# First loads issued by two queues, and every engine's order laid anew, in a decoder layer on eight cores

## The edit

Five of the first loads go from SyncE's queue to ScalarE's: the second copies of table and bucket matrix, the identity, and weights 0 and 1 (q and k, and v, of the first attention). On SyncE x[1] and ctx[0] come directly behind x[0]. VectorE waits for two semaphores instead of one before the tables are used.

```diff
 @block.sync
-            for r in BIAS_ROWS:
-                sp.dma_start(table_sb[r:r + BUCKETS, :], table).then_inc(sem("table_in"), 16)
-                sp.dma_start(bucket_sb[r:r + BUCKETS, :], c_bucket).then_inc(sem("table_in"), 16)
+            sp.dma_start(table_sb[0:BUCKETS, :], table).then_inc(sem("table_in"), 16)
+            sp.dma_start(bucket_sb[0:BUCKETS, :], c_bucket).then_inc(sem("table_in"), 16)
             sp.dma_start(xt[:, 0, :], x[0]).then_inc(sem("x0_in"), 16)
-            sp.dma_start(ident[:, :], c_ident).then_inc(sem("ident_in"), 16)
-            load_weight(0)
+            sp.dma_start(xt[:, 1, :], x[1]).then_inc(sem("x1_in"), 16)
+            sp.dma_start(ctxt[:, 0, :], ctx[0]).then_inc(sem("ctx0_in"), 16)
             for dst, src in ((parity, c_parity), (bprow, bp_a)):
                 sp.dma_start(dst[:], src).then_inc(sem("consts_in"), 16)
...
-            sp.dma_start(xt[:, 1, :], x[1]).then_inc(sem("x1_in"), 16)
-            load_weight(1)
-            sp.dma_start(ctxt[:, 0, :], ctx[0]).then_inc(sem("ctx0_in"), 16)
 @block.scalar
+            def load_weight(n):
+                s, w, src = ATTENTION_WEIGHTS[n]
+                nc.scalar.dma_start(raw[s, w][:, :, :], src.rearrange("(k p) n -> p k n", p=P)).then_inc(sem(f"in_{w}_{s}"), 16)
...
+            nc.scalar.dma_start(table_sb[P // 2:P // 2 + BUCKETS, :], table).then_inc(sem("table_in_low"), 16)
+            nc.scalar.dma_start(bucket_sb[P // 2:P // 2 + BUCKETS, :], c_bucket).then_inc(sem("table_in_low"), 16)
+            nc.scalar.dma_start(ident[:, :], c_ident).then_inc(sem("ident_in"), 16)
+            load_weight(n=0)
+            load_weight(n=1)
+            normalise_L(0)
             take_bias(0)
+            weight_leading(1)
             take_bias(2)
-            normalise_L(0)
+            normalise_L(1)
...
 @block.vector
-                dve.wait_ge(sem("table_in"), 16 * 4)
+                dve.wait_ge(sem("table_in"), 16 * 2)
+                dve.wait_ge(sem("table_in_low"), 16 * 2)
...
             L_moments(0)
             take_bias(1)
             take_bias(3)
-            L_xnT(0)
-            take_bias(5)
-            bqk_once()
-            take_bias(7)
             L_moments(1)
             weight_rest(1)
+            take_bias(5)
+            L_xnT(0)
+            take_bias(7)
+            bqk_once()
             weight_rest(0)
...
```

Beside that, `USES` (the order of the uses of the work banks, and their banks) and the lists of TensorE, VectorE, ScalarE and GpSimd are laid anew over the whole kernel; `SCORES`, the order of the score banks, stays. The operations are the same ones. An example from TensorE, for the last sequences:

```diff
             D_gate_up(6, 1)
             D_gate_up(6, 2)
             C_proj(7)
+            E_hT1(4)
             E_hT0(4)
-            E_hT1(4)
             E_down(4)
-            E_hT0(5)
             C_xqT(7)
             E_hT1(5)
+            E_hT0(5)
             D_gate_up(7, 0)
             D_gate_up(7, 1)
             E_down(5)
```

More of the change, by code:

```diff
@@ L58 @@
 OWN_SIGNAL = ("pv", "gu0", "gu1", "gu2", "piece", "bp")
-USES = ("L.xnT.0.1 A.ctxT.0.1 L.v.0.2 L.xnT.1.3 L.k.0.0 L.k.1.1 L.q.0.0 L.q.1.2 W.bp.0.3 L.mT.0.1 B.k.0.0 L.v.1.0 "
[15 rows of a table removed]
-        "E.hT1.7.1").split()
+USES = ("L.xnT.0.0 A.ctxT.0.0 L.v.0.3 L.xnT.1.3 L.q.0.1 L.k.0.0 L.k.1.2 W.bp.0.2 L.q.1.0 L.mT.0.1 B.k.0.0 L.v.1.3 "
[15 rows of a table added]
+        "E.down.7.2 E.hT1.7.1").split()
 SCORES = ("M.L.0 T.A.0 M.L.1 T.A.1 M.L.2 T.A.2 M.B.0 T.B.0 M.L.3 T.A.3 M.B.1 T.B.1 M.L.4 T.A.4 M.B.2 T.B.2 M.L.5 T.A.5 "
@@ L559, in _ @@
             round_batch(DOWN, 2)
+            round_x(0, 0)
             nmA(2)
+            round_x(0, 1)
+            rsqrt_A(2)
+            low_C(1)
             rsqrt_C(0)
             scale_x(0)
[L563 to L567, removed]
+            low_A(3)
             nmC(1)
             round_x(0, 2)
-            low_A(3)
-            round_x(1, 0)
+            rsqrt_L(6)
+            rsqrt_L(7)
             nmA(3)
             rsqrt_A(3)
+            rsqrt_C(1)
+            round_x(1, 0)
             round_x(1, 1)
-            rsqrt_C(1)
             scale_x(1)
             round_x(1, 2)
-            rsqrt_L(7)
             low_A(4)
@@ L592, in _ @@
             round_h(1, 0)
-            low_A(5)
             low_C(3)
             round_h(1, 1)
+            nmC(3)
             round_h(1, 2)
-            nmC(3)
             rsqrt_C(3)
+            low_A(5)
+            round_x(3, 0)
+            round_x(3, 1)
+            scale_x(3)
             nmA(5)
-            round_x(3, 0)
+            round_x(3, 2)
             rsqrt_A(5)
-            scale_x(3)
-            round_x(3, 1)
             low_C(4)
-            round_x(3, 2)
-            round_h(2, 0)
             nmC(4)
-            round_h(2, 1)
             low_A(6)
             round_x(4, 0)
+            rsqrt_C(4)
             round_x(4, 1)
             nmA(6)
+            round_h(2, 0)
+            rsqrt_A(6)
+            scale_x(4)
+            round_x(4, 2)
+            round_h(2, 1)
+            low_A(7)
             round_h(2, 2)
[L614 to L617, removed]
+            low_C(5)
             nmA(7)
-            round_x(4, 2)
             round_h(3, 0)
-            low_C(5)
+            nmC(5)
+            round_h(3, 1)
             rsqrt_A(7)
-            round_h(3, 1)
-            nmC(5)
-            round_h(3, 2)
+            rsqrt_C(5)
             round_x(5, 0)
-            rsqrt_C(5)
             scale_x(5)
@@ L630, in _ @@
             round_x(5, 2)
+            round_h(3, 2)
+            round_h(4, 0)
             low_C(6)
-            round_h(4, 0)
+            round_h(4, 1)
             nmC(6)
-            round_h(4, 1)
             rsqrt_C(6)
@@ L961, in _ @@
             A_ctxT(1)
+            take_piece(1)
+            A_attT(2)
+            L_q(3)
             normalise_L(4)
-            A_attT(2)
-            take_piece(1)
+            B_mT(0)
             B_k(1)
-            B_mT(0)
             L_xnT(4)
             sqA(1)
-            L_q(3)
+            take_piece(2)
             exps_B(0, 0)
@@ L989, in _ @@
             A_ctxT(2)
+            L_k(4)
             L_q(4)
-            L_xnT(5)
+            centre_x(0)
+            B_mT(1)
             sqC(0)
             take_piece(4)
-            B_mT(1)
-            centre_x(0)
+            L_xnT(5)
             exps_B(1, 0)
@@ L1013, in _ @@
             take_piece(8)
+            sqC(1)
             centre_x(1)
+            C_xqT(0)
+            B_yT(2)
             exps_A(4, 0)
@@ L1018, in _ @@
             exps_A(4, 3)
-            B_yT(2)
-            C_xqT(0)
-            sqC(1)
+            sqA(3)
+            normalise_L(6)
+            L_q(5)
             B_q(2)
-            sqA(3)
             tanh_chunk(0, 0)
-            L_q(5)
-            normalise_L(6)
-            tanh_chunk(0, 1)
             A_attT(4)
             normalise_A(3)
+            L_k(5)
+            tanh_chunk(0, 1)
+            normalise_L(7)
             B_mT(2)
@@ L1042, in _ @@
             ah(0)
-            L_xnT(7)
             B_q(3)
             L_mT(5)
+            L_xnT(7)
             C_xqT(1)
+            sqA(4)
+            exps_A(5, 0)
+            A_ctxT(4)
+            exps_A(5, 1)
             C_attT(2)
-            exps_A(5, 0)
-            exps_A(5, 1)
+            tanh_chunk(1, 0)
             exps_A(5, 2)
-            tanh_chunk(1, 0)
             exps_A(5, 3)
             tanh_chunk(1, 1)
+            normalise_A(4)
             E_hT1(0)
-            sqA(4)
-            B_v(3)
             L_v(6)
-            normalise_A(4)
+            E_hT0(0)
+            B_k(4)
             centre_x(2)
-            B_k(4)
-            B_mT(3)
             B_yT(4)
             sqC(2)
-            E_hT0(0)
+            B_mT(3)
             tanh_chunk(1, 2)
@@ L1068, in _ @@
             exps_B(3, 2)
+            L_k(6)
+            B_q(4)
             exps_B(3, 3)
-            B_q(4)
+            C_xqT(2)
+            B_v(3)
             A_attT(5)
-            C_xqT(2)
             ah(1)
             L_q(6)
-            tanh_chunk(2, 0)
-            L_k(6)
+            B_mT(4)
+            B_v(4)
             C_attT(3)
             L_q(7)
+            tanh_chunk(2, 0)
+            A_ctxT(5)
+            L_mT(6)
             tanh_chunk(2, 1)
-            B_mT(4)
-            B_v(4)
-            tanh_chunk(2, 2)
             sqC(3)
@@ L1097, in _ @@
             exps_A(6, 3)
+            L_k(7)
+            C_xqT(3)
+            C_attT(4)
+            normalise_A(5)
+            A_ctxT(6)
             B_v(5)
-            normalise_A(5)
-            C_attT(4)
             L_v(7)
-            B_k(5)
-            A_ctxT(6)
-            B_yT(5)
             ah(2)
             L_mT(7)
-            C_xqT(3)
-            B_q(5)
+            E_hT1(1)
+            sqC(4)
             centre_x(4)
@@ L1113, in _ @@
             exps_A(7, 1)
+            B_yT(5)
+            B_k(5)
             exps_A(7, 2)
@@ L1116, in _ @@
             exps_A(7, 3)
-            E_hT1(1)
+            B_q(5)
             sqA(6)
+            tanh_chunk(3, 2)
             B_mT(5)
             B_k(6)
-            tanh_chunk(3, 2)
-            sqC(4)
-            A_attT(7)
```

(214 more changed lines are left out.)

198 lines of the change are left out of this document (87 added, 111 removed), and 30 rows, old and new, of the table USES.

## The computation

```python
x = x + attn(layernorm(x), W_attn, b_attn, W_proj, b_proj, bias_table)   # 16 heads of 16, causal, + rel_bias
x = x + xattn(layernorm(x), ctx, ctx, mask, Wq, Wk, Wv, Wo)              # scores 128 x 128 a head, masked
x = x + ffn(layernorm(x), w_gate, w_up, w_down)                          # width 704

# in ffn:
h = silu(fp4(x) @ fp4(w_gate).T) * (fp4(x) @ fp4(w_up).T)
return fp4(h) @ fp4(w_down).T
```

## The kernel as it stood

| quantity | value |
|---|---|
| time before, median of 3 (lowest to highest) | 215.82 us (215.59 to 217.31) |
| the profiled execution's own time | 216.13 us |
| its span, from first to last instruction, slowest core | 214.3 us |
| spans of the eight cores | 212.8 to 214.3 us |
| mean granted TensorE clock of the cores | 0.987 to 1.000 |
| TensorE busy (matmul) | 191.0 us, 89% |
| VectorE busy | 184.1 us, 86% |
| ScalarE busy | 148.9 us, 69% |
| GpSimd busy | 123.0 us, 57% |
| HBM read and written by the core | 6.99 MB and 1.05 MB |

### One profiled run, no edit

How to read it: one execution, slowest core, us unless ns; L and a number is a source line. 1 busy time by engine, 2 the same in 40 slices (tenths; PEclk the granted TensorE clock), 3 DMA queues, 4 the chain that set the end, 5 groups by cost and what they waited for, 6 DMA issues and landing times.

```text
span 214.3 us, 7615 instructions; the slowest of 8 cores (212.8 to 214.3 us)
## 1 busy us (share of the span) xinstructions
PE 191.0 (89%) x3038; PEld 132.3 (62%) x3038; DVE 184.1 (86%) x395; ACT 148.9 (69%) x346; POOL 123.0 (57%) x195
## 2 busy tenths in 40 slices
PE   0549879999999999999999999999999999869962
PEld 0447445777766676567578667766876756435741
DVE  1496988999996998999599989979989999997893
ACT  2558998879799678689666838876794877546420
POOL 3134696299979946372825282766558547875400
PEclk9999999999999999999999999999999999987998
DMA  3889997223420000000000000000000000000001
GB/s 48 179 195 347 298 263 156 58 52 70 97 56 3 3 3 5 3 0 5 3 0 3 28 3 5 3 0 3 3 29 26 5 0 3 24 3 0 24 24 50
DMA packets 15433, 11.15 MB, mean 52 GB/s; under 512 B 6371, under 2 KB 14628, under 8 KB 15398
## 3 DMA queue, kind: packets, MB, share of 16 engines
q1 hardware_dynamic: 15398, 10.67, 19.4%
HBM read 6.99 MB, written 1.05 MB: 38 GB/s over the span
## 4 chain that ended last, share of the span: by engine, by line
PE 54%; DVE 25%; ACT 9%; issue 6%; POOL 3%; DMA 2%; SPq 1%; ACTq 0%; POOLq 0%; DVEq 0%
PE work L1861 7%; PE work L1841 4%; PE work L1712 4%; PE work L1736 4%; PE score L1826 4%; PE work L1885 3%; PE work L1865 3%; PE work L1693 3%; ACT probs L771 2%; DVE negmax_A L1296 2%; PE work L1717 2%; PE work L1871 2%; PE work L1740 2%; PE score L1807 2%; DVE negmax_B L1296 2%
## 5 line engine op out<-in xcount | busy, mean ns | idle before, releaser
L771 ACT ACTIVATE probs<-score 128x512 f32<-128x512 f32 x64 | 34.0, 603 | 4.8 <-PE score L1826 4.6
L1861 PE MATMUL work<-wgu,biasT 128*128 128x512 f16 (+1 forms) x84 | 20.1, 362 | 0.6 <-ACT biasT L719 0.5
L449 POOL TENSOR_TENSOR mlp<-mlp 128x704 f32<-128x704 f32 x7 | 11.7, 1676 | 14.9 <-ACT mlp L700 14.9
L1296 DVE TENSOR_REDUCE negmax_A<-score 128x8 bf16<-128x1024 f32 x16 | 18.9, 1215 | 0.5 <-PE score L1784 0.5
L1296 DVE TENSOR_REDUCE negmax_B<-score 128x8 bf16<-128x1024 f32 x16 | 18.8, 1213 | 0.3 <-PE score L1784 0.3
L1885 PE MATMUL work<-wd,bias_q 128*128 128x256 f16 x96 | 13.0, 289 | 2.9 <-ACT bias_q L719 2.9
L719 ACT ACTIVATE bias_q<-work 128x256 f16<-128x256 f32 (+1 forms) x16 | 7.8, 496 | 9.1 <-PE work L1871 8.9
L449 POOL TENSOR_TENSOR biasT<-biasT 128x256 f32<-128x256 f32 x7 | 5.1, 730 | 15.4 <-DVE biasT L1234 15.4
L1885 PEld LDWEIGHTS work<-wd,bias_q 128*128 128x128 f16 x96 | 9.4, 102 | 5.9 <-issue 3.5
L1861 PEld LDWEIGHTS work<-wgu,biasT 128*128 128x128 f16 x84 | 7.4, 98 | 7.3 <-issue 1.3
L452 POOL TENSOR_TENSOR mlp<-mlp 128x704 f32<-128x704 f32 x7 | 11.7, 1678 | 0.1
(11 more groups left out here) (248 smaller groups left out, 613.7 us busy)
## 6 DMA issues: line engine op xcount, KB each, us to landing
bias_rows<-biasT SPq DMA_DIRECT2D x16, 64.0 KB, 3.6
raw_qk<-raw_v_A SPq DMA_DIRECT2D x16, 64.0 KB, 2.1
out<-outt SPq DMA_DIRECT2D x8, 128.0 KB, 1.7
ctxt<-ctx SPq DMA_DIRECT2D x1, 896.0 KB, 14.4
mlp<-w_down SPq DMA_DIRECT2D x1, 704.0 KB, 9.1
mlp<-w_gate SPq DMA_DIRECT2D x1, 640.0 KB, 9.5
mlp<-w_up SPq DMA_DIRECT2D x1, 640.0 KB, 11.8
raw_qk<-wqk_a SPq DMA_DIRECT2D x1, 512.0 KB, 5.9
```

The lines of the kernel that those rows point to most:

```text
L449: nc.gpsimd.tensor_tensor(y, y, c, ALU.add).then_inc(sem(f"{name}_up"), 1)
L771: nc.scalar.activation(probs[:, k % SLOTS, :], score[p], ACT.Exp).then_inc(sem("probs"), 1)
L1296: nc.vector.tensor_reduce(negmax[OF[s]][b % 2][:, 2 * pair:2 * pair + 2, 0:HB], two.rearrange("p (b h t) -> p b h t", b=2, h=HB), AX_X, AL ...
L1861: nc.tensor.matmul(out2, xqT[b % 2][:, 0, k, :], wgu[:, wx, k, :, c0:c1], start=(k + wx == 0), stop=False)
```

## Forecast, written ahead of the run

The prediction took the start as limited by waits for landings and the middle by a nearly always busy TensorE; 215.8 us less 1.6 us at the start, with zero for the tail, gave 214.2 us, range 212.2 to 216.6.

## Measured

The kernel now needs 0.8% less time.

The changed kernel takes 214.68 us (median of 9, 214.27 to 214.92) against 215.85 us (215.39 to 217.31): a ratio of 0.992, 95% interval 0.9893 to 0.9947. The two medians lie 1.2 us apart, and the interval of the ratio allows a gain of 1.1 to 2.3 us. The forecast was 214.2 us, in a range of 212.2 to 216.6. The size fits; the parts it was made of don't, as the traces show.

A forecast was written before the change was run, and what follows sets the result against it.

The forecast's parts named there:

- The earlier landings would give 1.6 us: Start: value-weight wait 0.87 us plus wait for second row block's mean 1.77 us, 2.64 us of ScalarE waits, 1.6 kept.
- nothing saturated from 12 to 18 us: Start: TensorE busy 4.16 us and ScalarE 3.42 us of that stretch, so an earlier ScalarE starts everything sooner.
- The tables would be there 0.9 us earlier: Start: first bias cast waits 3.15 us for the fourth table transfer; two of four issues leave SyncE's queue, saving about 0.9 us.
- The middle has no room: 60 to 100 us: TensorE busy 38.94 of 40 us, so new orders save little and carry the earlier start through.
- the strongest way to the other side: Middle: new orders and banks make TensorE wait 1 us more in four stretches, ending at 218.2 us; slower by over 1%: 0.12.
- The tail gives nothing: Last 14 us: 10.43 us of VectorE work follows the last row block; few operations swapped there, counted as zero.

## Review

### Why the prediction was right in size and wrong in its parts

The time fell from 215.85 to 214.68 us, by 1.2 us; 1.6 us and 214.2 us had been forecast. The main cause is the new order of the middle, which the forecast had put at zero. From the first exponentials at 28 us to the gate product of sequence 6 at 181 us, the kernels with the new order take 152.4 to 152.8 us (five kernels, with old loads or new, old start or new), those with the old order 154.6 to 154.7 (three kernels): 2.0 us. A kernel that had this and the new tail, with loads and start of before, took 215.57 us where the kernel before took 216.98 beside it, a ratio of 0.9947 (0.9913 to 0.9981). The landings and the new orders of the start together give 0.8 us, and a low TensorE clock on the slowest core takes some 1.6 us back.

- *The earlier landings would give 1.6 us, out of 2.64 us of ScalarE's waits.* This is the step that failed first. The 1.77 us of waiting for the second block's mean did go. But the wait for the value weights grew from 0.87 to 2.07 us, as ScalarE arrived at it earlier; they landed earlier too, though they took 7.8 us from issue to landing instead of 4.6. The forecast had called nothing saturated from 12 to 18 us, where the DMA engines had a share of 0.92. The query and key weights were split at 14.3 us instead of 12.6, because more stood ahead of them. The first maxima begin at 22.1 us, as before (21.9); the first exponentials are 0.8 us earlier. With the new loads alone the kernel took 216.69 us (ratio 1.0009), as its VectorE had the old order. With the new orders alone the start was 2.0 us late and the time 217.16 us (1.004). Loads and the orders of the start are worth something only together.
- *The tables would be there 0.9 us earlier, as their issues go through two queues.* They came 0.3 us earlier: VectorE's first cast is at 4.46 us instead of 4.78. The last of the four was issued at 1.19 us instead of 2.09, as forecast, but the bucket matrices took 2.6 and 3.2 us from issue to landing instead of a median of 2.2. The Trainium skill, "DMA: Bandwidth & Descriptors", section "Issuing engines are not separate DMA queues", says that transfers started by several engines run on the same 16 DMA engines and only the issuing time is saved; these rows agree.
- *The middle has no room, as TensorE is busy for 38.94 of 40 us there.* This was wrong, and it is the larger error. Nor did the strongest way to the other side come true, that the new orders would make TensorE wait in the middle and the kernel end at 218.2 us: its idle time from 60 to 100 us fell from 1.06 to 0.26 us. From the first exponentials to the gate product of sequence 6, its idle time fell from 3.05 to 2.12 us and its busy time from 151.6 to 150.5 us (medians over the cores), so half of the gain came out of what counts as busy. On core 2, at full clock in both kernels, the span fell by 2.9 us, and TensorE's busy time fell with it, from 189.19 to 187.27 us, with the same 3035 matmuls at the same mean duration. Its idle time fell only by 1.0 us. The row of the products of probabilities and values, before and after (count | busy in all, mean ns of one):

```profile
L1841 PE MATMUL work<-probs,vpad_A 128*32 128x128 f32 x256 | 9.4, 277 | 0.0
```

```profile
L1847 PE MATMUL work<-probs,vpad_A 128*32 128x128 f32 x256 | 8.6, 276 | 0.0
```

  The timeline shows how. Before, of core 2:

```profile
31.12 0.65 PE L1841 MATMUL work<-probs,vpad_A 128*32 128x128 f32 x16
31.69 0.44 PE L1693 MATMUL work<-ident,xn 128*128 128x128 f32 x2
32.06 0.64 PE L1841 MATMUL work<-probs,vpad_A 128*32 128x128 f32 x16
...
41.57 1.08 PE L1841 MATMUL work<-probs,vpad_A 128*32 128x128 f32 x32
...
47.95 1.32 PE L1841 MATMUL work<-probs,vpad_A 128*32 128x128 f32 x32
```

  After, the same three sequences:

```profile
30.76 1.08 PE L1847 MATMUL work<-probs,vpad_A 128*32 128x128 f32 x32
31.77 0.44 PE L1699 MATMUL work<-ident,xn 128*128 128x128 f32 x2
...
41.13 1.08 PE L1847 MATMUL work<-probs,vpad_A 128*32 128x128 f32 x32
...
47.66 1.08 PE L1847 MATMUL work<-probs,vpad_A 128*32 128x128 f32 x32
```

  A group that runs through takes 1.08 us. Interrupted, it takes 1.32, and neither row has an idle time in brackets, since a matmul of 277 ns covers a shorter wait behind it. The group's busy time falls by 0.8 us in all, but that isn't all time won: in the first sequence the transposes (line L1693, then L1699) cut the group in two before, and its counted time of 1.29 us overlaps theirs. Group and transposes together took 1.58 us there (31.12 to 32.70) and take 1.45 us after (30.76 to 32.21). The rest of the 2.0 us is spread over many changes from one group to the next, and which reordered operation gave which tenth was not tried.
- *The tail gives nothing.* At full clock that held: from the first gate product of sequence 6 to the end core 2 takes 30.3 us before and 30.2 after. But the forecast had no term for the clock. Between the last attention and the last gate products TensorE is half idle (4.7 of 8 us busy on core 3), and on some cores the granted clock then falls to the lower level. In the kernel before this mostly fell on products with waits behind them and cost nothing: cores with a mean clock below 0.995 ended at 213.3 us, the others at 213.6 (medians). After, it falls on the last gate products: 212.6 against 210.5 us. In the traces the low clock begins 7.1 to 8.1 us behind the first gate product of sequence 6 on 14 of the 19 cores that have it with the tail in the old order (four kernels), and is over before the last gate products; on all 12 that have it with the new one (three kernels) it begins 11.0 to 11.8 us behind, and lies over them. As at least one of the eight cores was hit in each of the nine executions, the metric sees it. With TensorE kept busy through those waits by matmuls that nobody reads, no core had it over the last gate products, and the slowest ended at 211.4 us instead of 212.9. With the tail in the old order, the slowest ended at 211.8.
- The Trainium skill, "TensorE: Matmul & The Clock Gate", "Part 1: The HAM clock gate", says that the clock has two levels, that it is set by how busy TensorE has been, and that where it changes varies from run to run with a phase that the kernel doesn't set. The traces agree with the first, as the granted clock is full or half in each of them. The run with TensorE kept busy (0 of 32 spans of a core below 0.995, against 30 of 72 after the change) agrees with the second, and the eight cores, which run the same program at 0.992 or 1.000, with the third.

*The sum.* Start -0.8, middle -2.0, tail -0.1 make the median core 2.9 us shorter (213.69 to 210.75 in the profiled executions). The slowest core's distance from the median of those with a clock of 0.995 or more grows from 0.8 us (214.4 less 213.6) to 2.4 (212.9 less 210.5), so 1.6 us go back and 1.3 remain, against 1.2 measured between the medians (1.1 to 2.3 by the interval of the ratio; the 214.4 and 213.6 us are of later executions of the kernel before). That the forecast was near is luck: its surplus at the start (0.8 us too much), the missing middle (2.0 us too little) and the missing clock (1.6 us the other way) nearly cancel.

### What to carry to other kernels

A landing is worth what the orders behind it can take up: move the load and its consumers together, and judge neither alone. TensorE "busy for 99%" doesn't mean that its order has nothing left: compare the busy time of one group in several places, and look closer at one that takes longer with the same mean duration: it has waits inside, or another group between its parts. On eight cores, look at the spread before asking what a change saved: an idle stretch of TensorE directly ahead of dense products on the critical path can cost the slowest core as much as the change gives the others.

### What had not been expected of the hardware

Fourteen matmuls of pure filling (TensorE busy for 7.42 us instead of 4.67 in the 8 us where they stand) made the slowest core 1.5 us faster (212.9 to 211.4 us), as they kept the clock up, and the kernel 0.8 us faster (214.68 to 213.9 us). The 0.5 us of lead that the new start gave by itself, with the old middle and tail, was lost in full at the end, since the low clock then met the last gate products on four of eight cores (ratio 1.001 in spite of it). And by its place alone the low clock cost nothing in one kernel and 2.1 us in another.
